# Post-norm attention layer: weights and the first x groups fetched in 32 bit and cast on chip

**Trace summary.** One profiled execution on the slowest core, in us unless ns is written; L12 is line 12 of the kernel. 1 busy time (PEld: TensorE's weight loads), 2 busy tenths in 40 slices (PEclk: granted clock), 3 DMA queues, 4 the chain that ended last, 5 costly groups with the idle time before them and its releaser, 6 DMA issues.

```text
span 365.4 us, 5603 instructions; the slowest of 8 cores (360.9 to 365.4 us)
## 1 busy us (share of the span) xinstructions
PE 311.0 (85%) x1950; PEld 147.9 (40%) x1984; DVE 153.2 (42%) x325; ACT 137.1 (38%) x237; POOL 65.5 (18%) x70
## 2 busy tenths in 40 slices
PE   0669999887999979699999878889999897979980
PEld 0223443444455434344454433434455443434530
DVE  0002022766610893456000787256100488266453
ACT  0003022340499345114555155204555244404742
POOL 7991000027063000370000005220000000000000
PEclk9998999998999998989999999969999999989995
DMA  5999999999960055360000034500000011200022
GB/s 77 161 144 162 158 167 171 178 261 158 170 214 2 0 172 158 136 113 1 2 0 2 0 120 170 174 0 3 0 0 2 3 57 71 103 0 3 1 117 115
DMA packets 14843, 32.36 MB, mean 89 GB/s; under 512 B 1376, under 2 KB 5472, under 8 KB 14816
## 3 DMA queue, kind: packets, MB, share of 16 engines
q0 software_dynamic: 10496, 16.78, 28.8%
q1 hardware_dynamic: 4320, 15.22, 12.4%
HBM read 38.29 MB, written 8.39 MB: 128 GB/s over the span
## 4 chain that ended last, share of the span: by engine, by line
PE 62%; DVE 13%; issue 9%; DMA 6%; ACT 6%; POOL 2%; DVEq 0%; ACTq 0%; POOLq 0%
PE pb L190 21%; PE pb L304 17%; PE pb L219 11%; PE pb L180 8%; DMA wv_sb<-wv 6%; DVE xr L652 3%; DVE ao_sb L615 2%; DVE smax L574 2%; ACT sq_out L458 2%; PE pb L334 2%; DVE ssum L589 2%; ACT k_fm L404 1%; PE pb L316 1%; POOL x_fm L774 1%; POOL wv_sb L760 1%
## 5 line engine op out<-in xcount | busy, mean ns | idle before, releaser
L304 PE MATMUL pb<-wo_sb,ao_sb 128*128 128x512 bf16 x248 | 61.6, 412 | 1.3 <-issue 0.7
L334 PE MATMUL pb<-swt_sb,rc_fm 128*128 128x512 bf16 x248 | 55.3, 379 | 1.1 <-issue 0.8
L769 POOL TENSOR_TENSOR xr<-xr,bo_rows 128x1024 f32<-128x1024 f32 x16 | 37.6, 2374 | 97.8 <-DMA xr<-x 97.8
L219 PE MATMUL pb<-wv_sb,x_fm 128*128 128x512 bf16 x186 | 43.9, 390 | 7.8 <-DVE xr L652 7.4
L190 PE MATMUL pb<-x_fm,wk_sb 128*128 128x512 bf16 x187 | 42.0, 379 | 0.3
L190 PE MATMUL pb<-x_fm,wq_sb 128*128 128x512 bf16 x188 | 41.6, 379 | 0.3 <-issue 0.2
L574 DVE TENSOR_REDUCE smax<-pb 128x8 f32<-128x512 f32 x16 | 10.9, 684 | 73.4 <-PE pb L242 73.4
L443 ACT ACTIVATE sq_out<-xr,negmean 128x1024 bf16<-128x1024 f32 x16 | 18.3, 1146 | 60.1 <-DVE rc_tm L641 60.1
L304 PEld LDWEIGHTS pb<-wo_sb,ao_sb 128*128 128x128 bf16 x256 | 26.5, 105 | 34.7 <-issue 9.5
L334 PEld LDWEIGHTS pb<-swt_sb,rc_fm 128*128 128x128 bf16 x256 | 24.5, 98 | 28.3
L630 DVE SCALAR_TENSOR_TENSOR xr<-pb,xr 128x512 f32<-128x512 f32 x32 | 22.0, 688 | 24.1 <-PE pb L304 24.1
(11 more groups left out here) (50 smaller groups left out, 252.3 us busy)
## 6 DMA issues: line engine op xcount, KB each, us to landing
y<-xr SPq DMA_DIRECT2D x16, 512.0 KB, 2.8
xr<-x SPq DMA_DIRECT2D x12, 512.0 KB, 4.3
x_fm<-xt POOLq DMA_DIRECT2D x3, 1024.0 KB, 41.4
wv_sb<-wv POOLq DMA_DIRECT2D x8, 256.0 KB, 14.1
wq_sb<-wq POOLq DMA_DIRECT2D x8, 256.0 KB, 26.8
wk_sb<-wk POOLq DMA_DIRECT2D x8, 256.0 KB, 35.3
wo_sb<-wo POOLq DMA_DIRECT2D x1, 2048.0 KB, 56.7
xr<-x POOLq DMA_DIRECT2D x4, 512.0 KB, 58.9
```

The lines of the kernel that those rows point to most:

```text
L219: mm = e.matmul(pb[j % 4][:, :], x_fm[g % 2][:, kk * GTOK + s * 128: kk * GTOK + (s + 1) * 128], wv[:, kk * D + hf * 512: kk * D + (hf + 1 ...
L304: mm = e.matmul(pb[j % 4][:, :], ao[:, s * D + kk * 128: s * D + (kk + 1) * 128], wo[:, kk * D + hf * 512: kk * D + (hf + 1) * 512], start ...
L334: mm = e.matmul(pb[j % 4][:, :], rcf[:, s * D + kk * 128: s * D + (kk + 1) * 128], swt[:, kk * D + hf * 512: kk * D + (hf + 1) * 512], sta ...
L769: e.tensor_tensor(xr[:, sl * D:(sl + 1) * D], xr[:, sl * D:(sl + 1) * D], bob[:, :], ALU.add).then_inc(s_xb, 1)
```

**Timings so far.**

| | us |
|---|---|
| median of 3 runs | 367.79 |
| lowest, highest | 367.15, 369.66 |
| profiled execution, its time | 366.92 |
| span of its slowest core (all cores 360.9 to 365.4) | 365.4 |
| PE / DVE / ACT / POOL busy | 311.0 / 153.2 / 137.1 / 65.5 |
| granted TensorE clock, by core | 0.957 to 0.966 |
| GpSimd's queue (software_dynamic) | 16.78 MB, 28.8% of 16 engines' span |
| SyncE's queue (hardware_dynamic) | 15.22 MB, 12.4% of 16 engines' span |

**Reference program.**

```python
# layer 0, x: (8, 2048, 1024) float32; H = 8 heads of dk = 128, blocks of 64 tokens
q = (src @ Wq + bq).reshape(B, nb, 64, H, dk)        # k and v in the same way
scores = jnp.einsum('bnqhd,bnkhd->bhnqk', q, k) * dk ** (-0.5)
probs = jax.nn.softmax(scores, axis=-1)
out = jnp.einsum('bhnqk,bnkhd->bnqhd', probs, v).reshape(B, S, D)
attn = out @ Wo + bo
x = layernorm(x + attn)                              # no gain, no bias, eps 1e-5
x = layernorm(x + jnp.einsum('bsi,oi->bso', x, jnp.sign(weight)))
```

**Patch.** GpSimd's queue keeps only the `xt` groups 2 and 3. All weights, and `xt` groups 0 and 1, are fetched by SyncE's queue in float32, in pieces of 128 x 1024, into the eight slots of the ring `xr`, and cast to bf16 by an engine: the first 28 pieces (`xt` 0, `wv`, `wq`, `wk`) by VectorE, the next 12 (`xt` 1, `wo`) by GpSimd. A piece's transfer is issued when the cast of the piece eight places ahead has ended. The bias columns `bcol` are fetched behind piece 15, the rows of `bo` behind the 40th piece. `wf` goes through slots 4 to 7, and ScalarE's sign reads it there. The host packs `xt` so that each partition's part of a group is contiguous.

```diff
+        head = []
+        for jj in range(4):
+            head += [("xt0", jj), ("wv", 2 * jj), ("wv", 2 * jj + 1)]
+        head += [("wq", kk) for kk in range(NCH)] + [("wk", kk) for kk in range(NCH)]
+        n_dve = len(head)
+        head += [("xt1", jj) for jj in range(4)] + [("wo", kk) for kk in range(NCH)]
...
             def v0():
                 for kk in range(NCH):
-                    e.wait_ge(s_xt0[kk], 16)
-                    e.wait_ge(s_wv[kk], 16)
+                    e.wait_ge(s_cd, cast_n("wv", kk))
...
-            def qk0(w, s_w, before, s_done):
+            def qk0(w, name, before, s_done):
                 for kk in range(NCH):
-                    e.wait_ge(s_w[kk], 16)
+                    e.wait_ge(s_cd, cast_n(name, kk))
...
             def sign(kk):
-                e.wait_ge(s_wf[kk], 16)
+                sl = 4 + kk % 4
+                e.wait_ge(s_x[sl], 16 * (len(head) // NX + 1 + kk // 4))
                 e.activation(swt[:, kk * D:(kk + 1) * D],
-                             swt[:, kk * D:(kk + 1) * D],
+                             xr[:, sl * D:(sl + 1) * D],
                              AF.Sign).then_inc(s_sign, 1)
...
+            def cast(i):                                   # VectorE
+                e.wait_ge(s_x[i % NX], 16 * (i // NX + 1))
+                e.tensor_copy(dst_of(*head[i]),
+                              xr[:, (i % NX) * D:(i % NX + 1) * D]).then_inc(s_cd, 1)
+
+            for i in range(13):
+                cast(i)
+            for j in range(1, 8, 2):
+                v_out(j)
+            for i in range(13, 21):
+                cast(i)
             e.wait_ge(s_bcol, 16)
             for j in range(1, 8, 2):
-                v_out(j)
-            for j in range(1, 8, 2):
                 qk_out(j, q_fm, 0, s_pq, s_dq)
+            for i in range(21, n_dve):
+                cast(i)
...
         def sp_program(e):
-            e.dma_start(bcol[:, :], bcol_h).then_inc(s_bcol, 16)
-            e.dma_start(
-                bob[:, :], bass.AP(bo_h.tensor, 0, [[0, 128], [1, D]])
-            ).then_inc(s_bo, 16)
+            def load_head(i):
...
+                if i >= NX:
+                    if i - NX < n_dve:
+                        e.wait_ge(s_cd, i - NX + 1)
+                    else:
+                        e.wait_ge(s_cp, i - NX - n_dve + 1)
+                sl = i % NX
+                e.dma_start(xr[:, sl * D:(sl + 1) * D], src).then_inc(s_x[sl], 16)
+
+            def load_wf(kk):
+                sl = 4 + kk % 4
+                if kk < 4:
+                    e.wait_ge(s_cp, len(head) - n_dve - 4 + kk + 1)
+                else:
+                    e.wait_ge(s_sign, kk - 3)
+                e.dma_start(xr[:, sl * D:(sl + 1) * D],
+                            wf_h[kk * 128:(kk + 1) * 128, :]).then_inc(s_x[sl], 16)
...
-            e.wait_ge(s_wf[NCH - 1], 16)
+            for i in range(len(head)):
+                load_head(i)
+                if i == 15:
+                    e.dma_start(bcol[:, :], bcol_h).then_inc(s_bcol, 16)
+            e.dma_start(
+                bob[:, :], bass.AP(bo_h.tensor, 0, [[0, 128], [1, D]])
+            ).then_inc(s_bo, 16)
+            for t in range(4):
+                e.wait_ge(s_cp, len(head) - n_dve - 8 + t + 1)
+                load_x(t)
+            for kk in range(NCH):
+                load_wf(kk)
             for t in range(4, NX):
+                e.wait_ge(s_sign, t + 1)
                 load_x(t)
...
         def gp_program(e):
...
-                load_w(wv, wv_h, kk, s_wv)
-            for kk in range(NCH):
-                load_w(wq, wq_h, kk, s_wq)
-            for kk in range(NCH):
-                load_w(wk, wk_h, kk, s_wk)
...
+            for i in range(n_dve, len(head)):
+                cast(i)
```

More of the change, by code:

```diff
@@ L29, in build_program @@
     x_h = nc.dram_tensor("x", [S, D], F32, kind="ExternalInput").ap()
-    xt_h = nc.dram_tensor("xt", [D, S], F32, kind="ExternalInput").ap()
+    xt_h = nc.dram_tensor("xt", [NG, 128, NCH * GTOK], F32, kind="ExternalInput").ap()
     wq_h = nc.dram_tensor("wq", [D, D], F32, kind="ExternalInput").ap()
@@ L95, in build_program @@
               for i in range(8)]
-        s_xp = [sem(f"x_first_in{i}") for i in range(4)]
-        s_x = [sem(f"x_tm_in{i}") for i in range(NX)]
+        s_x = [sem(f"xr_in{i}") for i in range(NX)]
         s_y = [sem(f"y_out{i}") for i in range(NX)]
[L102 to L108, removed]
+        s_xt = [sem(f"xt_in{i}") for i in range(2)]
+        s_bcol, s_bo = sem("bcol_in"), sem("bo_in")
+        s_cd, s_cp = sem("dve_cast"), sem("pool_cast")
         s_pv, s_pq, s_pk = sem("pe_v"), sem("pe_q"), sem("pe_k")
@@ L125, in build_program, with cast_n, dst_of @@
         s_ident, s_xb = sem("pool_ident"), sem("pool_x_bo")
+        head = []
[4 more added lines that the diff above has]
+        head += [("xt1", jj) for jj in range(4)] + [("wo", kk) for kk in range(NCH)]
+        def cast_n(name, kk):
+            i = head.index((name, kk))
+            return i + 1 if i < n_dve else i - n_dve + 1
+        def dst_of(name, kk):
+            buf = {"xt0": x_fm[0], "xt1": x_fm[1], "wv": wv, "wq": wq, "wk": wk,
+                   "wo": wo}[name]
+            return buf[:, kk * D:(kk + 1) * D]
         def got(e, j, g, s_act, s_dve_):
@@ L197, in q @@
             def q(g):
-                e.wait_ge(s_xt[g], 16)
+                if g == 1:
+                    e.wait_ge(s_cp, cast_n("xt1", 3))
+                else:
+                    e.wait_ge(s_xt[g - 2], 16)
                 for j in range(8):
@@ L294, in oproj @@
                 if t == 0:
-                    e.wait_ge(s_wo, 16)
+                    e.wait_ge(s_cp, cast_n("wo", NCH - 1))
                 e.wait_ge(s_dao, 2 * t + 2)
@@ L341, in pe_program @@
             v0()
-            qk0(wq, s_wq, got_v, s_pq)
-            qk0(wk, s_wk, got_q, s_pk)
+            qk0(wq, "wq", got_v, s_pq)
+            qk0(wk, "wk", got_q, s_pk)
             for s in range(4):
@@ L724, in sp_program @@
         def sp_program(e):
-            e.dma_start(bcol[:, :], bcol_h).then_inc(s_bcol, 16)
-            e.dma_start(
-                bob[:, :], bass.AP(bo_h.tensor, 0, [[0, 128], [1, D]])
-            ).then_inc(s_bo, 16)
+            def load_head(i):
+                name, kk = head[i]
+                if name == "xt0" or name == "xt1":
+                    src = xt_h[int(name[2]), :, kk * D:(kk + 1) * D]
+                else:
+                    src = {"wv": wv_h, "wq": wq_h, "wk": wk_h, "wo": wo_h}[name][
+                        kk * 128:(kk + 1) * 128, :]
+                if i >= NX:
+                    if i - NX < n_dve:
+                        e.wait_ge(s_cd, i - NX + 1)
+                    else:
+                        e.wait_ge(s_cp, i - NX - n_dve + 1)
[5 more added lines that the diff above has]
+                    e.wait_ge(s_cp, len(head) - n_dve - 4 + kk + 1)
+                else:
+                    e.wait_ge(s_sign, kk - 3)
+                e.dma_start(xr[:, sl * D:(sl + 1) * D],
+                            wf_h[kk * 128:(kk + 1) * 128, :]).then_inc(s_x[sl], 16)
             def load_x(t):
@@ L753, in load_xt, with cast @@
             def load_xt(g):
[L754 to L761, removed]
+                e.dma_start(x_fm[g % 2][:, :], xt_h[g, :, :]).then_inc(s_xt[g - 2], 16)
+            def cast(i):
+                e.wait_ge(s_x[i % NX], 16 * (i // NX + 1))
+                e.tensor_copy(dst_of(*head[i]),
+                              xr[:, (i % NX) * D:(i % NX + 1) * D]).then_inc(s_cp, 1)
             def add_bo(t):
                 sl = t % NX
[L765 to L768, removed]
+                e.wait_ge(s_x[sl], 16 * (len(head) // NX + (0 if sl < 4 else 2)
+                                         + t // NX + 1))
                 e.tensor_tensor(
@@ L771, in add_bo @@
                     bob[:, :], ALU.add).then_inc(s_xb, 1)
-            for kk in range(NCH):
-                e.dma_start(
-                    x_fm[0][:, kk * GTOK:(kk + 1) * GTOK],
-                    xt_h[kk * 128:(kk + 1) * 128, 0:GTOK]).then_inc(s_xt0[kk], 16)
-                load_w(wv, wv_h, kk, s_wv)
-            for kk in range(NCH):
-                load_w(wq, wq_h, kk, s_wq)
-            for kk in range(NCH):
-                load_w(wk, wk_h, kk, s_wk)
             e.memset(ident[:, :], 1.0).then_inc(s_ident, 1)
@@ L842 @@
     nc = _NC_CACHE[0]
-    in_maps = [dict(ws, x=x[c], xt=np.ascontiguousarray(x[c].T)) for c in range(8)]
+    in_maps = [dict(ws, x=x[c], xt=np.ascontiguousarray(
+        x[c].reshape(NG, GTOK, NCH, 128).transpose(0, 3, 2, 1)).reshape(
+            NG, 128, NCH * GTOK)) for c in range(8)]
     res = run_bass_kernel_spmd(nc, in_maps, core_ids=list(range(8)))
```

**Outcome.** New time over old: 1.0184, so slower.

| | before | after |
|---|---|---|
| median, us (4 runs each) | 368.69 | 375.43 |
| lowest, highest | 367.15, 369.66 | 374.56, 375.84 |
| ratio, 95% interval | | 1.0184 [1.0137, 1.0231] |
| spans of the cores, us | 360.9 to 365.4 | 366.9 to 374.2 |
| granted TensorE clock, by core | 0.957 to 0.966 | 0.945 to 0.958 |

The kernel became 1.8% slower. Each ratio is to the kernel before of the same measurement; it is not the quotient of the two medians, and differs from it by up to 0.1%. The changed kernel itself was not run again, so it is compared with the experiments by the ratios.

What follows compares the result with a forecast made beforehand. It took the kernel as bound by TensorE, waiting for transfers. Its sum, 3.6 - 1.7 - 0.5 = 1.4 us gained, about 2.3 with weight on columns coming sooner, led to 365.5 us forecast, range 360.5 to 370.5.

Steps and rivals of the forecast that it cites:

- this wait: Before ScalarE takes out any v bank: it waits for the bias columns, which stand behind piece 15, until 30.4 us.
- the slow clock after it: On TensorE in q of group 0, after about 4 us idle: slower matmuls, 1.7 us taken back.
- late sign tiles: On k of group 1: the last four sign tiles, fetched only once ScalarE has freed slots, cost about 0.5 us.
- the time at which the columns land and q starts: In group 0: columns land at 30.4 us and q starts at about 31.2 us, 3.6 us earlier.
- The start of the stream: SyncE's queue at the kernel's start: first issue and landing by about 4 us.
- The rate: SyncE's queue of float32 pieces of 0.524 MB: 1.56 us a piece by the profile, taken as 1.65.
- the end of v: TensorE in group 0: piece 12 lands at 24 us, so v ends near 27 us.
- columns that come sooner: Ahead of q of group 0: up to 5 us more gain, given some weight, raising 1.4 us to about 2.3.
- The first part of the change: TensorE in group 0: v needs twelve float32 pieces from SyncE's queue, and an earlier start of q can be won.
- VectorE's casts: On VectorE, about 0.75 us a cast; those for q and k fit between its evictions.
- GpSimd's casts: On GpSimd: twelve casts, at no more than 2.3 us, end at about 80 us, before the output projection.
- the strongest way to the slower side: GpSimd's casts beside VectorE's softmax take 3 us or more, `wo` comes late and softmax slows: 372 us.

**Why the prediction was wrong.**

**The cause of the loss.** ScalarE waits for the bias columns before it takes out any result of v, though it does not use them there. The change puts these 12 KB behind the sixteenth 0.5 MB piece of weights and x, so that they land at 35.0 us on the slowest core instead of within 2 us of their issue at the start. v ends at 30.9 us, and TensorE stands idle for 6.27 us before q; then q takes 16.77 us instead of 14.15. With the columns first in the queue and all else as changed, the kernel took 367.98 us instead of 375.43, 1.0039 of the kernel before instead of 1.0184: 1.45 of the 1.84 percentage points lost. With only ScalarE's wait moved behind its v evictions it took 367.41 us, 1.0020 of the kernel before. The kernel before, with nothing but the columns fetched late, took 379.92 us instead of 366.84.

**What the prediction saw.** It named this wait, put it in its sum, and added the slow clock after it. It forecast a start of q 3.6 us earlier, took back 1.7 us for the clock and 0.5 us for late sign tiles, and so expected a gain. For the clock, q measured 2.0 us longer on the average of the cores: that term was nearly right. The windows view shows the granted clock of that stretch (the columns are the window and its length, busy time and instructions of PE, PEld, DVE, ACT and POOL, the clock, the DMA share and GB/s); first the changed kernel, whose clock of 0.82 means that part of the time ran at 1.2 instead of 2.4 GHz, after 6.27 us of idleness:

```profile
37.00:53.00 16.00, 15.81 (x61) 6.66 (x62) 3.22 (x6) 1.97 (x5) 0.00 (x0) 0.82 1.01 327
```

and the kernel before, idle for 0.59 us ahead of q:

```profile
35.00:49.00 14.00, 13.95 (x64) 6.29 (x65) 1.74 (x3) 2.59 (x6) 0.00 (x0) 1.00 1.06 158
```

**The step that failed: the time at which the columns land and q starts.** The prediction said 4 + 16 x 1.65 = 30.4 us for the columns (a first landing by about 4 us, then 1.65 us a piece) and 31.2 us for q, 3.6 us earlier than before. Measured were 35.0 us and 37.19 us on the slowest core, 36.8 us on average, 3.5 us later than before. With the 2.0 us of clock, k of group 0 started 5.5 us later than before where the sum had it 1.9 us earlier. Two terms were mis-sized:

- The start of the stream. The formula has the first piece landed at 4 + 1.65 = 5.7 us; its cast started at 9.66 us on the slowest core, 4 us later (the piece landed at 8.4 us on the mean of the cores). The rate was nearly right: from the first cast at 9.66 us to the twelfth at 28.09 us the pieces came 18.43 / 11 = 1.68 us apart (1.72 us on the mean of the cores, over sixteen pieces). The windows view of the changed kernel shows that the transfer engines were busy early on and moved little, then moved more:

```profile
4.00:6.00 2.00, 0.00 (x0) 0.00 (x0) 0.00 (x0) 0.00 (x0) 0.00 (x0) 1.00 1.08 139
6.00:8.00 2.00, 0.00 (x0) 0.00 (x0) 0.00 (x0) 0.00 (x0) 0.00 (x0) 1.00 0.82 80
...
10.00:12.00 2.00, 0.00 (x0) 0.00 (x0) 1.00 (x2) 0.00 (x0) 0.00 (x0) 1.00 0.92 330
```

  The trace of the kernel before had the hint: v could start only at 12.5 us, though its first transfer was issued at 2.5 us. The prediction set the first landing at about 4 us without using it. Float32 pieces on the other queue came hardly sooner (v at 12.0 us before and 11.6 us after, averages of the cores). Why the first microseconds are slow was not tested.
- ScalarE's table load of 1.28 us. In the kernel before it also stood ahead of the first v eviction, but ran at 32.8 us, under the last matmuls of v. Behind the wait for the columns nothing hides it. Together 4.6 us for the columns and 1.28 us for the table are 5.9 of the 6.0 us between 31.2 and 37.19 us.

An estimate of a margin was missing too: the sum put the end of v near 27 us and the columns 3.4 us behind it, so every further microsecond of delay of the columns was a full microsecond of loss. The same late start moved the end of v to 30.7 us on average, so even without the wait q started only 1.9 us earlier than before (columns first) or 2.9 us (ScalarE's wait moved behind its v evictions). The prediction gave weight only to columns that come sooner, worth up to 5 us more, and none to columns that come later; the range from 360.5 to 370.5 us left no room for it.

**What was right.** The first part of the change does what it promises: v ends 2.1 us earlier on average, and with the columns out of the way q starts 1.9 us earlier. VectorE's casts (0.69 us) fit in between, but for a wait of 0.23 us ahead of the second chunk of k. GpSimd's casts take 1.04 us and are done 11 us before `wo` is wanted, so the strongest way to the slower side, as the prediction put it (casts of 3 us or more that make `wo` late), is not the one that came true.

**The other loss, that no term stood for.** Even with the columns first the kernel is no faster, though q starts 1.9 us earlier. GpSimd's adds of `bo` to tiles 4 to 7 then run at about 114 to 123 us on the slowest core instead of 104 to 113 us, beside VectorE's bf16 normalising of the probabilities of group 1, which takes 1.06 to 2.74 us instead of 0.69. With the adds held until VectorE has finished the output tiles, the kernel took 366.45 us, 0.9986 of the kernel before against 1.0039, and the normalising took 0.69 us on all cores. Put into the kernel before, by holding its adds until the first scores of group 1, the same collision costs 1.0% (370.41 us instead of 366.89), and of the 3.2 us by which the output projection of group 1 then comes late, 1.7 are waits of TensorE and 1.5 the slower clock behind them. This is the second cause, shown from both sides. The prediction looked at the casts for such a collision, and not at the adds that they push back.

How the stretching works can be read from the numbers. When the kernel before had its adds moved there, the first add began at 119.77 us. Alone, four adds take 9.27 us, 2.32 us each, so the second ends at about 119.77 + 2 x 2.32 = 124.4 us. The normalising began at 123.55 us and ended at 124.98 us, 0.6 us after that add, and the four adds took 10.17 us instead of 9.27. So VectorE waits for the add that runs, then GpSimd waits for VectorE. The run with the columns first fits: the last add ended at 113.80 + 9.27 = 123.07 us and the normalising at 121.95 + 1.66 = 123.61 us, 0.5 us after it. VectorE's sum over the probabilities, which has one input in SBUF where the normalising has two, kept its 0.68 us beside the same adds. The Trainium skill says this too (SBUF — State Buffer, "Who interferes with whom"): a VectorE instruction with two inputs in SBUF contends with a GpSimd instruction that reads SBUF, over a pair of ports that acts as an exclusive lock. These runs agree, 1.43 and 1.75 us for 0.69.

**What is left.** With both repaired, the columns first and the adds held, the kernel is at 0.9986 [0.9964, 1.0009], no difference, although q starts 2.0 us earlier. By the stage starts 0.6 us of that is left at the scores of group 1 and again at v of group 1, and 0.15 us at the output projection behind it: three cores instead of one ran the first part of that v slowly. k of group 1 takes 1.1 us longer than before from its start to the scores, and all of it is a wait of TensorE for ScalarE to take out k: 0.49 us on the mean of the cores before, 1.58 us now. In the kernel before, then with both repaired, on the slowest core of each:

```profile
117.21 0.70 PE L242 MATMUL pb<-k_fm,q_fm 128*64 128x64 bf16 x32 [0.49 <-ACT k_fm L404]
```

```profile
117.19 0.70 PE L260 MATMUL pb<-k_fm,q_fm 128*64 128x64 bf16 x32 [1.54 <-ACT k_fm L422]
```

In that stretch ScalarE waits for late sign tiles, here in the run with the columns first:

```profile
106.83 1.06 ACT L492 ACTIVATE swt_sb<-xr 128x1024 bf16<-128x1024 f32 x1 [0.32 <-DMA xr<-wft]
...
112.08 1.06 ACT L492 ACTIVATE swt_sb<-xr 128x1024 bf16<-128x1024 f32 x1 [0.57 <-DMA xr<-wft]
```

The prediction allowed 0.5 us for it. That these waits are what makes ScalarE late is argued, not shown; no run isolates them.

**What to carry to other kernels.**

When a queue is refilled with large pieces, list the small transfers in it and ask for each which engine waits for it and where: 12 KB behind sixteen pieces of 0.5 MB cost 5.5 us of waiting and 2.0 us of clock here (means of the cores), and either moving the transfer to the front or moving the wait behind the work that does not need it got them back. Date the first landing of a stream from the trace (when did the first consumer start, when was the first transfer issued), not from the rate. And a delayed GpSimd instruction is not free because nobody waits for it: ask beside which VectorE operation it will now run.

**What the runs showed of the hardware.**

- A 12 KB transfer, alone in its queue, took 7.7 to 8.6 us to land while the other queue kept the 16 transfer engines busy, and 1.6 to 1.9 us in the first microseconds of the kernel before. In the same queue as the large pieces it took 11.8 us from its issue on the slowest core and landed 0.2 us behind the piece ahead of it (0.2 to 0.6 us on the other cores but one, where it was 1.5 us). The Trainium skill (DMA: Bandwidth & Descriptors, "Queues, rings and completion order") says that each transfer engine takes the work of one queue in order; that order of landing agrees. It also says that such an engine takes turns between queues packet by packet; no run here shows the turns, and being in a queue of its own did not make the transfer quick.
- On the slowest core of the changed kernel the transfer engines were busy from 4 us on, yet moved 139 and 80 GB/s in the stretches from 4 to 6 and from 6 to 8 us, against 313 GB/s over the stretch from 10 to 35 us. The other cores moved 131 to 213 and 107 to 205 GB/s in the two early stretches, and 313 to 332 GB/s in the late one.
- A 512-wide bf16 VectorE operation of 0.69 us with two inputs in SBUF took 1.43 and 1.75 us beside GpSimd's float32 adds of 2.3 us, up to 2.74 us in the changed kernel with the columns first. The profile shows it as a longer operation, not as idle time ahead of it.
- ScalarE's table load took 1.28 us and came only when the wait ahead of ScalarE's first instruction had ended: at 32.83 us, hidden under TensorE's work, before; at 35.16 us, with TensorE idle, after.
- GpSimd cast a 128x1024 tile from float32 to bf16 in 1.04 us, where its float32 add of the same shape took 2.32 us; VectorE's cast took 0.69 us.
- In the kernel before all eight cores were idle for 2.15 to 2.17 us ahead of v of group 1; seven then ran its first 48 matmuls in 10.52 us and one in 12.21 us (granted clock 1.00 on core 0, 0.86 on the one). The length of the wait alone did not decide the clock.
